# A transformer-like stack of eight layers on eight cores: where GpSimd begins its share of each layer

## The chip, the cores and the metric

The kernel runs on one Trainium2 chip, on 8 cores. Each core works on its own 4 of 32 sequences (256 tokens of 128 features each), and the cores exchange nothing. The metric is the device time of the slowest core in microseconds, as the median of several executions.

A core has five engines with a queue of their own each: TensorE (PE) multiplies matrices into the banks of PSUM, VectorE (DVE) and ScalarE (ACT) work elementwise on SBUF and PSUM, GpSimd (POOL) works elementwise on SBUF alone, and SyncE (SP) issues the transfers. An engine runs its queue in order; the queues wait for one another by semaphores.

## The reference

Eight layers follow one another, and behind each stands a residual and a layer norm:

```python
x = layernorm(x + L0_attn(x)); x = layernorm(x + L0_ffn(x))   # a0, f0
x = layernorm(x + L1_attn(x)); x = layernorm(x + L1_ffn(x))   # a1, f1
x = layernorm(x + L2_attn(x)); x = layernorm(x + L2_ffn(x))   # a2, f2 (8 experts, top 2, and a shared one)
x = layernorm(x + L3_attn(x)); x = layernorm(x + L3_ffn(x))   # a3, f3 (8 experts, top 2)
```

The last attention, a3, has 8 heads of 16 features with biases: `probs = softmax(q @ k.T / sqrt(128))`, `ctx = probs @ v`. The experts of f2 compute `silu(x @ Wg) * (x @ Wu) @ Wd`, those of f3 compute `z = (x @ W1 + b1) * (x @ W2 + b2)`, `o = g * sigmoid(g) * (z @ Wl + bl)` with `g = z @ Wg + bg`, and `o @ W3 + b3`; each takes the two best experts of a router.

## The kernel before, in words

A core's 1024 tokens are 8 tiles of 128. A layer (named a0, f0, a1, f1, a2, f2, a3, f3 as above) takes them in two steps of 4 tiles; a0 and a1 take them in 16 groups of heads. All orders are written out by hand: for every engine a loop over the layers issues the instructions, with `wait_ge` on semaphores ahead of those that need it.

**The layer norm** (`layer_norm`, line 1895) stands on VectorE. Four `bn_stats` read the residual sum `r`, four `bn_aggr` give mean and variance `mv`, then GpSimd computes the inverse standard deviation in two tiny instructions (`inverse_std`, lines 601 and 603), and VectorE applies it in four `tensor_scalar` of 128x128 (line 1907), which write `xres` and count `x_done` up. Between the aggregation and these four a caller can place other VectorE work (`meanwhile`). TensorE turns the new x for the next layer (`turn_x`, line 1167), which waits for `x_done`.

**GpSimd's share** is a loop over the layers (line 630). Each layer opens with `start` (line 373), which waits for the first `bn_stats` of the last layer norm of the layer before. The inverse standard deviation of that layer norm stands ahead of it in the queue, so the layer's first work follows directly behind line 603. This work is: the placed weights of a1 in f0 and of a3 in f1 (`spread`), a memset of `vh` in a1, three *lower parts* in a2 and five in f2 (`lower_part`, line 628), two memsets of `v3` in a3 (line 658), and two lower parts in f3. A lower part is `weight - upper part` for a product whose operands are split in two; TensorE waits for it by `w_lower`, at the start of f2 for three and for the others further on. The upper parts come from ScalarE (line 747).

**The routing** (`route`, line 2143) of f2 and f3 is a chain of tiny VectorE instructions on 128x32 and 128x4 elements. In f2 it stands in two parts ahead of the first product (`product(0, 0, 0)`, line 2229), which frees a bank for TensorE (line 1340), and in a third part ahead of the second one.

**The last attention** takes four units u = 0 to 3 in each step i. For each, TensorE computes the scores (line 1679), VectorE takes the maximum over the heads and subtracts it (`maximum`, lines 2313 and 2315, `sub_done`), ScalarE takes the exponential (line 1083), TensorE sums it (line 1694), VectorE takes the reciprocal (`inverse`, line 2322, `rec`), and GpSimd multiplies the probabilities of the 8 heads by it (line 696, 128x2048), counting `p_done`. For u = 3 VectorE takes 5 heads (line 2326) and GpSimd 3. TensorE's contexts (line 1709) wait for `p_done`; so does `inverse` for u = 2 and 3, which waits for the multiplication two units earlier. In step 0 VectorE also makes the lower parts of q and k of step 1 (`lower_parts`, line 2207, two inputs in SBUF). `values` (line 2305) writes into `v3` and waits until both its memsets are done. In step 1 GpSimd's queue holds also lower parts of f3's weights: two right behind step 0's layer norm and one behind the first multiplication.

**The gates of f3** on VectorE: two products (`gates`, line 2368, one input in PSUM), then the lower parts of z (line 2372, two inputs in SBUF), for which TensorE's gate product (line 1777) waits.

Of the kernel before, what the change touches and what calls it, by code (L numbers as in the profile page):

```python
# [71 lines left out]
def build(nc, d, out):  # L72
# [300 lines left out]
    def start(eng, l):  # L373

        if l != LAYERS[0]:
            eng.wait_ge(common["bn"], (sems[l]["steps before"] - 1) * TPI + 1)
# [197 lines left out]
    def _(pool):  # L574
# [48 lines left out]
        def lower_part(l, n):  # L623

            t = sems[LAYERS[LAYERS.index(l) + 1]]
            w, upper_, lower = SPLIT[l][n]
            pool.wait_ge(t["w_upper"], n + 1)
            pool.tensor_tensor(lower, w, upper_.bitcast(F32), op=ALU.subtract).then_inc(t["w_lower"], 1)

        for l in LAYERS:  # L630
            s = sems[l]
            start(pool, l)
            if l == "a0":
                pool.memset(ones_r[:, :].bitcast(F32), 1.0).then_inc(aug_ready, 1)
                spread("a0", 0)
                pool.wait_ge(x_loaded[0], 16)
            if l in ("a0", "a1"):
                pool.memset(vh, 0.0).then_inc(s["zeroed"], 1)
            if l == "f0":
                spread("a1", 14)  # L640
            if l == "f1":
                spread("a3", 21)

                parts = [ident[0:2 * E2, n * E2:(n + 1) * E2].rearrange("p (e a) -> p e a", a=1).broadcast_to([2 * E2, E2, P])
                         for n in range(2)]
                pool.tensor_tensor(pick_share, parts[0], parts[1], op=ALU.add).then_inc(aug_ready, 1)
            if l == "a2":
                for n in range(3):
                    lower_part(l, n)
            if l == "f2":  # L650
                for n in range(3, len(SPLIT["a2"])):
                    lower_part("a2", n)
            if l == "f3":
                lower_part("a3", 3)
                lower_part("a3", 5)
            if l == "a3":
                for v in v3:
                    pool.memset(v, 0.0).then_inc(s["zeroed"], 1)

            def add_next(b):  # L660

                pool.wait_ge(*x_at(s, b))
                o = b % 2 * S
                pool.tensor_tensor(xs[:, o:o + S - 1], xT[:, o:o + S - 1], xT[:, o + 1:o + S], op=ALU.add)\
                    .then_inc(s["xs_ready"], 1)
                pool.tensor_tensor(xs[:, o + S - 1:o + S], xT[:, o + S - 1:o + S], xT[:, o:o + 1], op=ALU.add)\
                    .then_inc(s["xs_ready"], 1)

            def slot(n):

                if l == "a0" and EARLY <= n + 3 < NG:
                    split(s, n + 3)
                if l == "a0" and n in (LEFT_AT[("x", 2)], LEFT_AT[("x", 3)]):
                    add_next(2 if n == LEFT_AT[("x", 2)] else 3)
                if l == "a0" and 0 <= n - PIECES_FROM - 1 < len(SPLIT[l]):
                    lower_part(l, n - PIECES_FROM - 1)
                if n >= 7 and n % GROUPS == 3:
                    inverse_std_half(s, n // GROUPS - 1)

            def step(i, more):  # L680
                if l == "f2":

                    for j in range(1, E2 + 1):
                        if i and j == 3:
                            inverse_std(s, i - 1)
                        pool.wait_ge(*W(s, "share_evac", i, E2, j))
                        for c, (c0, n) in enumerate(CH2):
                            pool.wait_ge(*W(s, "u_evac", i, 26, 2 + chunk(j, c) + 1))
                            h = h2[(9 * i + j) % 2][0:n, c, :]
                            pool.tensor_tensor(h, h, share2[0:n, j % 2, :], op=ALU.mult).then_inc(s["scaled"], 1)  # L690
                if l == "a3":

                    for u in range(4):
                        pool.wait_ge(*W(s, "rec", i, 4, u + 1))
                        h = OWN3 if u == 3 else 0
                        pool.tensor_tensor(e3[u][:, h:HEADS3, :], e3[u][:, h:HEADS3, :], rden3[:, u % 2, :]  # L696
                                           .rearrange("p (a n) -> p a n", a=1).broadcast_to([P, HEADS3 - h, S]), op=ALU.mult)\
                            .then_inc(s["p_done"], 1)
                        if i == STEPS - 1 and u == 0:
                            lower_part(l, 2)  # L700

            if l == "a0":
                add_next(0)
                add_next(1)
            if l in TURNS:
                for n in range(NG + EARLY):
                    slot(n)
            for i in range(0 if l in TURNS else STEPS):
                step(i, i + 1 < STEPS)
                if l != "f2" or i + 1 == STEPS:  # L710
                    inverse_std(s, i)
                if i == STEPS - 2 and l == "a3":
                    lower_part(l, 0)
                    lower_part(l, 1)

# [1132 lines left out]
    def _(dve):  # L1848
# [46 lines left out]
        def layer_norm(s, i, meanwhile=None):  # L1895

            for t in range(TPI):
                dve.bn_stats(stats[:, t, :], r[:, t, :]).then_inc(s["bn"], 1)
            dve.wait_ge(*W(s, "bn", i, TPI, TPI))
            dve.memset(carrier[:, :], 0.0)  # L1900
            for t in range(TPI):
                dve.bn_aggr(mv[:, t, :], stats[:, t, :]).then_inc(s["agg"], 1)  # L1902
            if meanwhile:
                meanwhile()
            dve.wait_ge(*W(s, "rstd_ready", i, 2, 2))
            for t in range(TPI):
                dve.tensor_scalar(xs_of(i, t, 1), r[:, t:t + 1, :], mv[:, t, 0:1], rstd[:, 1, t:t + 1],  # L1907
                                  ALU.subtract, ALU.mult).then_inc(s["x_done"], 1)
# [387 lines left out]
        def attn3():  # L2296
# [42 lines left out]
            for i in range(STEPS):  # L2339
                more = i + 1 < STEPS  # L2340
                for u in range(4):
                    if u < 3:
                        maximum(i, u + 1)
                    if more:
                        lower_parts(i + 1, (2 * u, 2 * u + 1))
                    inverse(i, u)
                last_probabilities(i)
                resid(i, 0)
                if more:
                    values(i + 1)  # L2350
                    maximum(i + 1, 0)
                else:
                    take_lower(*after("a3", i))
                resid(i, 1)
                dve.wait_ge(*W(s, "resid", i, 2, 4 + 2))
                layer_norm(s, i)

        def ffn3():
            s = sems["f3"]
# [153 lines left out]
```

## Time and profile before

| | |
|---|---|
| median of 3 runs | 780.53 us (780.0 to 782.8) |
| profiled execution | 783.61 us |
| its span, slowest core (5) | 781.8 us |
| spans of the eight cores | 770.6 to 781.8 us |
| PE busy | 665.7 us, 85% |
| DVE busy | 512.8 us, 66% |
| ACT busy | 387.2 us, 50% |
| POOL busy | 231.2 us, 30% |
| chain of waits, by engine | PE 65%, DVE 18%, ACT 6%, issue 6% |

The profile is of one execution; its own time is 3.1 us above the median. "Busy" is the time in which an engine has an instruction running, a stalled one too: an instruction that waits for something inside its own execution looks like a long one. So a group's mean that lies far above its median is worth a look. The rows of a timeline give start, duration, engine, line and operation, and in brackets how long the engine was idle and who released it; "x4" are four merged instructions, whose duration is that of all four together.

### The profile page before, as it was taken

Reading aid. Unit: us, or ns where it says so; the run is one execution under the profiler, and the core shown is the slowest. Engines: PE = TensorE matmul, PEld = TensorE weight load, DVE = VectorE, ACT = ScalarE, POOL = GpSimd, SP = SyncE. Lnnn points to the kernel's source line nnn. Section 1 sums busy time; section 2 is a strip of 40 time slices with the busy share of each in tenths; the row PEclk is TensorE's granted clock in tenths of the full one; section 3 lists DMA queues with packets and bytes.
Section 4 is the critical chain, followed back from the end, with each engine's and each line's share of the span. In section 5 each row is a group of like instructions: output and inputs, shape, how many; then the busy total and the mean of one; then the engine's idle time right before and its main releaser. Section 6 shows DMA issues by size and latency. Waiting matters only on the chain.

```text
span 781.8 us, 10418 instructions; the slowest of 8 cores (770.6 to 781.8 us)
## 1 busy us (share of the span) xinstructions
PE 665.7 (85%) x3724; PEld 476.3 (61%) x3724; DVE 512.8 (66%) x934; ACT 387.2 (50%) x621; POOL 231.2 (30%) x186
## 2 busy tenths in 40 slices
PE   5799989997999974767999999595465999999995
PEld 3566547785666423535775776363353888878884
DVE  4887744325688334387657657897966866687664
ACT  4587785532777543434554555672241433343330
POOL 3156640001000033163663664153685000000000
PEclk9999999997799797698999999798797899999998
DMA  2221000000000080000000000920000000000000
GB/s 62 69 84 31 21 2 1 1 0 1 2 2 3 2 234 2 0 1 0 1 1 0 1 1 7 319 54 1 0 1 0 1 1 1 1 14 1 1 1 13
DMA packets 23493, 18.34 MB, mean 23 GB/s; under 512 B 3801, under 2 KB 22162, under 8 KB 23442
## 3 DMA queue, kind: packets, MB, share of 16 engines
q1 hardware_dynamic: 23442, 17.68, 8.0%
q8 instruction: 30, 0.49, 0.3%
q14 instruction: 21, 0.17, 0.1%
HBM read 17.02 MB, written 0.52 MB: 22 GB/s over the span
## 4 chain that ended last, share of the span: by engine, by line
PE 65%; DVE 18%; ACT 6%; issue 6%; SPq 3%; DMA 1%; POOL 1%; POOLq 0%; DVEq 0%; ACTq 0%
PE banks L1340 15%; PE banks L1373 6%; PE banks L1777 5%; PE banks L1788 5%; PE banks L1615 4%; PE banks L1197 4%; DVE xres L1907 4%; PE banks L1250 4%; PE banks L1797 3%; PE banks L1209 3%; PE banks L1233 2%; SPq L459 2%; DVE neg_max L1954 2%; PE banks L1694 2%; DVE mid L2315 2%
## 5 line engine op out<-in xcount | busy, mean ns | idle before, releaser
L1340 PE MATMUL banks<-xTr,early_r 128*128 128x512 f32 (+1 forms) x368 | 107.9, 413 | 6.8 <-DVE early L2229 6.8
L1954 DVE TENSOR_REDUCE neg_max<-banks 128x4 f32<-128x1024 f32 x64 | 78.3, 1223 | 29.4 <-PE banks L1209 22.7
L690 POOL TENSOR_TENSOR early<-early 128x512 f32<-128x512 f32 (+1 forms) x48 | 71.4, 1513 | 55.4 <-DVE early L2229 43.7
L1340 PEld LDWEIGHTS banks<-xTr,early_r 128*128 128x128 f32 (+1 forms) x368 | 68.5, 191 | 29.1 <-DVE early L2229 7.2
L601 POOL TENSOR_TENSOR rstd<-mv,epsc 128x4 f32<-128x4 f32 x12 | 2.4, 198 | 260.6 <-DVE mv L1902 260.6
L776 ACT ACTIVATE early<-banks 128x1024 f32<-128x1024 f32 x64 | 64.8, 1013 | 5.9 <-PE banks L1233 5.6
L2236 DVE TENSOR_TENSOR early_r<-early,wg_upper 128x512 fp32r<-128x512 f32 (+2 forms) x52 | 43.5, 843 | 35.5 <-ACT wg_upper L1012 35.5
L1197 PE MATMUL banks<-xT,aug 128*128 128x256 f32 x192 | 57.5, 430 | 3.4 <-ACT xT L740 1.9
L1107 ACT ACTIVATE mid<-banks,early 128x512 f32<-128x512 f32 x32 | 22.0, 688 | 74.7 <-PE banks L1340 71.2
L1907 DVE TENSOR_SCALAR xres<-r,mv,rstd 128x128 f32<-128x128 f32 x48 | 44.6, 1007 | 11.2 <-POOL rstd L603 11.2
L1340 PE MATMUL banks<-xTr,w_upper 128*128 128x512 f32 x128 | 43.9, 426 | 7.1 <-DVE mid L2368 6.4
L1209 PE MATMUL banks<-k_p,q_p 64*128 64x256 f32 (+1 forms) x256 | 35.1, 354 | 13.4 <-DVE neg_max L1954 10.7
L696 POOL TENSOR_TENSOR mid<-mid 128x2048 f32<-128x2048 f32 (+1 forms) x8 | 33.4, 4177 | 38.5 <-DVE mid L2322 38.4
L1197 PEld LDWEIGHTS banks<-xT,aug 128*128 128x128 f32 x192 | 37.2, 213 | 11.0 <-ACT xT L740 2.3
L1209 PEld LDWEIGHTS banks<-k_p,q_p 64*128 64x128 f32 (+1 forms) x256 | 21.3, 203 | 35.2 <-issue 16.0
L1373 PE MATMUL banks<-early_r,w_upper 128*128 128x512 f32 x128 | 41.7, 400 | 0.1
L1694 PE MATMUL banks<-mid,ident 128*128 128x256 f32 x128 | 34.4, 429 | 7.4 <-ACT mid L1083 7.3
L2229 DVE TENSOR_TENSOR early<-banks,early 128x512 f32<-128x512 f32 (+2 forms) x52 | 35.5, 683 | 5.9 <-PE banks L1340 5.8
L1003 ACT ACTIVATE early<-banks 128x512 f32<-128x512 f32 (+2 forms) x52 | 31.1, 597 | 13.1 <-PE banks L1340 10.7
L1694 PEld LDWEIGHTS banks<-mid,ident 128*128 128x128 f32 x128 | 27.5, 219 | 15.0 <-ACT mid L1083 9.6
L1250 PE MATMUL banks<-early 128*32 128x256 f32 x512 | 36.5, 405 | 0.0
L609 POOL TENSOR_TENSOR rstd<-mv,epsc 128x2 f32<-128x2 f32 x8 | 1.7, 214 | 117.3 <-DVE mv L1983 117.3
(268 smaller groups left out, 1547.9 us busy)
## 6 DMA issues: line engine op xcount, KB each, us to landing
early<-in_L_ffn_h_wT SPq DMA_DIRECT2D x8, 256.0 KB, 3.1
early<-in_L_ffn_W SPq DMA_DIRECT2D x2, 1024.0 KB
early<-in_L_ffn_Wg SPq DMA_DIRECT2D x2, 1024.0 KB
early<-in_L_ffn_Wl SPq DMA_DIRECT2D x2, 1024.0 KB
mid<-in_L_ffn_Wg SPq DMA_DIRECT2D x1, 1408.0 KB, 9.4
mid<-in_L_ffn_Wu SPq DMA_DIRECT2D x1, 1408.0 KB, 13.1
mid<-in_L_ffn_Wd SPq DMA_DIRECT2D x2, 512.0 KB, 14.6
early<-in_L_ffn_W SPq DMA_DIRECT2D x2, 512.0 KB
```

The costliest lines, as they stand in the source:

```text
L690: pool.tensor_tensor(h, h, share2[0:n, j % 2, :], op=ALU.mult).then_inc(s["scaled"], 1)
L776: act.activation(pT[g % 2][:, 4 * pair:4 * pair + 4, :], banks[:, 0:2, :].rearrange("p b (k q) -> p (b k) q", k=2), ACT.Exp, scale=float(H ...
L1197: ins = pe.matmul(bk[:, j_ * S:(j_ + 1) * S], aug[:, j_, col, :], xT[:, o:o + S], start=True, stop=True)
L1209: ins = pe.matmul(bank[2 + m][:, q * S:(q + 1) * S], q_p[rows_, col, o + q * P:o + (q + 1) * P], k_p[rows_, col, o:o + S], start=True, sto ...
L1250: ins = pe.matmul(bank[4][32 * hh:32 * hh + 32, 0:S], vh[:, b % 2 * 2 + k, HU * j + hh, :], pT[g % 2][:, 2 * hh + k, :], start=(k == 0), s ...
L1340: ins = pe.matmul(to, w[a], x[:, b, :], start=(k == 0), stop=(k == 2))
L1373: ins = pe.matmul(bank[c][:, :], w[a][:, k, c * P:(c + 1) * P], h[part][:, k, :], start=((part, k, a) == (0, 0, 0)), stop=((part, k) == OR ...
L1694: ins = pe.matmul(bank[6 + u % 2][:, 0:S], ident[:, :], e3[u][:, h, :], start=(h == 0), stop=(h == HEADS3 - 1))
L1777: ins = pe.matmul(bank[2 + c][:, :], WGr[a][f][:, e, c * P:(c + 1) * P], z3r[e % 2][:, b, f, :], start=(f == 0 and n == 0), stop=(f == 1 a ...
L1907: dve.tensor_scalar(xs_of(i, t, 1), r[:, t:t + 1, :], mv[:, t, 0:1], rstd[:, 1, t:t + 1], ALU.subtract, ALU.mult).then_inc(s["x_done"], 1)
L1954: dve.tensor_reduce(neg_max[:, g % 2, :, 2 * pair:2 * pair + 2].rearrange("p q b -> p b q"), banks[:, 2:4, :].rearrange("p b (q n) -> p b ...
L2236: dve.tensor_tensor(h2r[1][b][0:n, c, :], h2[b][0:n, c, :], h2r[0][b][0:n, c, :].bitcast(F32), ALU.subtract)\
```

## The change

Four edits, three on GpSimd's queue and one on VectorE's. First, a layer of GpSimd's loop waits for all of `x_done` of the layer before it instead of the first `bn_stats`. Second, the multiplication by `rden3` over 8 heads (u = 0, 1, 2) is issued as two over 4 heads each; the second counts `p_done`. Third, in a3 the two lower parts behind step 0's layer norm wait for that layer norm's `x_done`. Fourth, VectorE's maximum for step 1, u = 1 is issued inside step 0's layer norm, between aggregation and line 1907, instead of behind it.

```diff
@@ GpSimd's loop over the layers
-            start(pool, l)
+            if l != LAYERS[0]:
+                pool.wait_ge(common["x_done"], s["steps before"] * TPI)
@@ a3, in step(i, more)
                     for u in range(4):
                         pool.wait_ge(*W(s, "rec", i, 4, u + 1))
                         h = OWN3 if u == 3 else 0
+                        if not h:
+                            pool.tensor_tensor(e3[u][:, 0:HEADS3 // 2, :], e3[u][:, 0:HEADS3 // 2, :], rden3[:, u % 2, :]
+                                               .rearrange("p (a n) -> p a n", a=1).broadcast_to([P, HEADS3 // 2, S]), op=ALU.mult)
+                            h = HEADS3 // 2
                         pool.tensor_tensor(e3[u][:, h:HEADS3, :], e3[u][:, h:HEADS3, :], rden3[:, u % 2, :]
                                            .rearrange("p (a n) -> p a n", a=1).broadcast_to([P, HEADS3 - h, S]), op=ALU.mult)\
                             .then_inc(s["p_done"], 1)
@@
                 if i == STEPS - 2 and l == "a3":
+                    pool.wait_ge(*W(s, "x_done", i, TPI, TPI))
                     lower_part(l, 0)
                     lower_part(l, 1)
@@ VectorE, attn3
                 for u in range(4):
-                    if u < 3:
+                    if u < 3 and (i, u) != (1, 0):
                         maximum(i, u + 1)
@@
                 dve.wait_ge(*W(s, "resid", i, 2, 4 + 2))
-                layer_norm(s, i)
+                layer_norm(s, i, (lambda: maximum(1, 1)) if more else None)
```

VectorE's queue around step 0's layer norm in a3, before (`mid` holds the probabilities, `rden3` and the contexts; L1907 is the last step of the layer norm, L2313 and L2315 are a maximum and its subtraction, L2322 the reciprocal):

```order
L1902 BN_AGGR mv<-stats 128x2 x4
L1907 TENSOR_SCALAR xres<-r,mv,rstd 128x128 x4
L2313 TENSOR_REDUCE max<-banks 128x256
L2315 TENSOR_TENSOR mid<-banks,max 128x2048
L2322 RECIPROCAL mid<-banks 128x256
L2313 TENSOR_REDUCE max<-banks 128x256
L2315 TENSOR_TENSOR mid<-banks,max 128x2048
```

The same place in the changed kernel, whose line numbers are up to 6 higher:

```order
L1908 BN_AGGR mv<-stats 128x2 x4
L2319 TENSOR_REDUCE max<-banks 128x256
L2321 TENSOR_TENSOR mid<-banks,max 128x2048
L1913 TENSOR_SCALAR xres<-r,mv,rstd 128x128 x4
L2328 RECIPROCAL mid<-banks 128x256
L2319 TENSOR_REDUCE max<-banks 128x256
L2321 TENSOR_TENSOR mid<-banks,max 128x2048
```

One maximum with its subtraction has moved ahead of the four instructions that write x; nothing else changes place.

GpSimd's queue from the same layer norm on, before (L601 and L603 are the inverse standard deviation, L628 lower parts of f3's weights, L696 probabilities):

```order
L603 TENSOR_TENSOR rstd<-rstd,mhalf 128x4
L628 TENSOR_TENSOR early_r<-early,w_upper 128x2048 x2
L696 TENSOR_TENSOR mid<-mid 128x2048
L628 TENSOR_TENSOR early_r<-early,wg_upper 128x2048
L696 TENSOR_TENSOR mid<-mid 128x2048 x2
L696 TENSOR_TENSOR mid<-mid 128x768
```

And in the changed kernel:

```order
L603 TENSOR_TENSOR rstd<-rstd,mhalf 128x4
L628 TENSOR_TENSOR early_r<-early,w_upper 128x2048 x2
L698 TENSOR_TENSOR mid<-mid 128x1024
L701 TENSOR_TENSOR mid<-mid 128x1024
L628 TENSOR_TENSOR early_r<-early,wg_upper 128x2048
L698 TENSOR_TENSOR mid<-mid 128x1024
L701 TENSOR_TENSOR mid<-mid 128x1024
L698 TENSOR_TENSOR mid<-mid 128x1024
L701 TENSOR_TENSOR mid<-mid 128x1024
L701 TENSOR_TENSOR mid<-mid 128x768
```

Nothing moves on GpSimd: three instructions of 2048 elements have become six of 1024, and the first lower part carries a wait for x_done.

## Rows read from the trace of the kernel before

**Rows 1.** One line asked for: line 1907, durations in ns min/median/max.

```profile
L1907 DVE TENSOR_SCALAR xres<-r,mv,rstd x48: 328/340/7405, 158.6 to 778.7; 128x128 f32<-128x128 f32 x48
```

**Rows 2.** Timeline, from f1 into a2: start, duration, engine, line, operation.

```profile
305.08 6.26 POOL L628 TENSOR_TENSOR early_r<-mid,early_r 128x1408 fp32r<-128x1408 f32 x2
305.15 6.79 DVE L1907 TENSOR_SCALAR xres<-r,mv,rstd 128x128 f32<-128x128 f32 x4 [1.40 <-POOL rstd L603]
...
311.99 1.12 PE L1167 MATMUL banks<-ident,xres 128*128 128x128 f32 x4 [3.46 <-DVE xres L1907]
```

**Rows 3.** Timeline, from a2 into f2; the second row is one of the four.

```profile
344.09 8.31 DVE L1907 TENSOR_SCALAR xres<-r,mv,rstd 128x128 f32<-128x128 f32 x4 [1.40 <-POOL rstd L603]
...
344.48 7.41 DVE L1907 TENSOR_SCALAR xres<-r,mv,rstd 128x128 f32<-128x128 f32 x1
...
344.85 6.95 POOL L628 TENSOR_TENSOR mid_r<-mid,w_upper 128x1024 fp32r<-128x1024 f32 x3
...
352.75 0.19 DVE L2158 TENSOR_TENSOR rt<-rt,rs 128x32 f32<-128x32 f32 x1
...
355.82 1.65 PE L1340 MATMUL banks<-xTr,early_r 128*128 128x512 f32 x3 [6.78 <-DVE early L2229]
```

**Rows 4.** Timeline, from f2 into a3.

```profile
488.86 1.84 POOL L658 MEMSET early<- 128x1024 f32 x2
...
494.63 1.11 DVE L1907 TENSOR_SCALAR xres<-r,mv,rstd 128x128 f32<-128x128 f32 x4
...
495.65 0.68 DVE L2305 TENSOR_TENSOR early<-banks,bv 128x512 f32<-128x512 f32 x1
```

**Rows 5.** Timeline, a3 from step 0's layer norm to its last piece.

```profile
543.18 0.74 PE L1679 MATMUL banks<-q,k 64*128 64x256 f32 x8 [1.49 <-DVE mid L2315]
...
546.11 8.96 POOL L628 TENSOR_TENSOR early_r<-early,w_upper 128x2048 fp32r<-128x2048 f32 x2
546.18 9.50 DVE L1907 TENSOR_SCALAR xres<-r,mv,rstd 128x128 f32<-128x128 f32 x4 [1.40 <-POOL rstd L603]
555.59 2.28 DVE L2313 TENSOR_REDUCE max<-banks 128x256 f32<-128x2048 f32 x1
...
560.11 1.75 DVE L2322 RECIPROCAL mid<-banks 128x256 f32<-128x256 f32 x1
...
583.04 1.49 DVE L2326 TENSOR_TENSOR mid<-mid 128x1280 f32<-128x1280 f32 x1
583.09 3.11 POOL L696 TENSOR_TENSOR mid<-mid 128x768 f32<-128x768 f32 x1 [2.98 <-DVE mid L2322]
```

**Rows 6.** Timeline, from a3 into f3.

```profile
594.30 9.55 DVE L1907 TENSOR_SCALAR xres<-r,mv,rstd 128x128 f32<-128x128 f32 x4 [1.40 <-POOL rstd L603]
...
605.19 1.35 DVE L2372 TENSOR_TENSOR mid_r<-mid,mid_r 128x512 fp32r<-128x512 f32 x2
...
608.56 1.05 PE L1777 MATMUL banks<-mid_r,wg_upper 128*128 128x512 f32 x2
```

**Rows 7.** Timeline, from f0 into a1.

```profile
183.88 1.80 POOL L638 MEMSET early<- 128x2048 f32 x1
...
184.65 1.68 DVE L1907 TENSOR_SCALAR xres<-r,mv,rstd 128x128 f32<-128x128 f32 x4
```

**Rows 8.** Timeline, a3 step 0: GpSimd's multiplication and VectorE's lower parts.

```profile
525.38 4.52 POOL L696 TENSOR_TENSOR mid<-mid 128x2048 f32<-128x2048 f32 x1 [2.95 <-DVE mid L2322]
...
525.57 4.88 DVE L2207 SCALAR_TENSOR_TENSOR q<-aug,rows,early 128x512 fp32r<-128x512 f32 x1 [0.27 <-ACT early L990]
530.38 0.74 DVE L2207 SCALAR_TENSOR_TENSOR k<-aug,rows,early 128x512 fp32r<-128x512 f32 x1
```

**Rows 9.** All cores: span and mean granted TensorE clock, as a share.

```profile
core 0: 770.6 us, clock 0.937
...
core 5: 781.8 us, clock 0.923
```

**Rows 10.** A stretch: length, busy time of PE, PEld, DVE, ACT, POOL, granted clock.

```profile
312.00:316.00 4.00, 2.86 (x10) 2.16 (x11) 1.20 (x4) 1.51 (x5) 0.00 (x0) 0.50 0.00 0
```

## The prediction

> **What bounds the kernel now.** I read the page first: TensorE is busy most of the span, but the chain of waits also holds stretches of VectorE, and the group of line 1907 (the last step of each layer norm) has a mean of 1007 ns. Asked for that line alone, the trace shows where this mean comes from: the median is 340 ns and the longest takes 7405 ns [rows 1]. Then I read the timelines around each layer norm. Four of them are stretched, and each time GpSimd runs the subtractions of line 628 beside them: four instructions of line 1907 take 6.79, 8.31, 9.50 and 9.55 us where an undisturbed four take 1.11 [rows 2 to 6]. What starts first holds the other: the four of 305.15 begin 0.07 us behind GpSimd's two of 305.08 and end 0.6 us behind them. The change lets GpSimd begin only when the four are through. So each place is worked out by itself: what the four give back, who was waiting for them, and what GpSimd's later start holds up instead. After = times of this profile as they would be without the shift of what lies ahead.
>
> **Ends of the first three layers.** At the start of layer a1 a memset of 1.80 us lies beside the four, which take 1.68 [rows 7]; behind them they take 1.11 and the maxima behind them follow at once: -0.6. The memset ends by 187.7, and its reader comes about 8 us later. Bounds 0 and -0.6. The copies for a1's and a3's projections move by under 1 us at places where nobody reads them; 0.
>
> **Into a2.** The four end at 306.3 instead of 311.9, but TensorE has its two scores until 308.5 (it waits 3.46 us ahead of its turn of x at 311.99, not more) [rows 2]. So the turn comes at 308.5, ScalarE's copy and first exponential 3.5 earlier. GpSimd's 6.26 us then run to 312.6 beside maxima and copies out of PSUM; VectorE's other instructions there read PSUM and one SBUF input at most, and I find none of that kind held. -3.5; bounds -5.7 (all that the four give back) and -3.
>
> **Into f2.** The four end at 345.2 instead of 352.4, and VectorE comes to the routing. But GpSimd now starts here: 0.45, 0.45 and three of 2.32 (6.95 for three), until about 353.1 [rows 3]. The routing has eight tiny instructions with two inputs in SBUF ahead of the product that TensorE waits for 6.78 us. A two-input instruction of line 2207, 0.74 us when free, takes 4.88 beside a GpSimd multiplication [rows 8]: so I take such instructions as held, the tiny ones too, which no row shows. Before, the second of the routing's (line 2158) stood at 352.75; held until GpSimd is through it stands at 353.1, +0.35. If one passes at each gap, five pass and some 0.2 is won. I take +0.1. If the tiny ones are not held, the product follows 2.75 us behind 345.2, some 6.8 earlier, and the bounds are +0.4 and -6.8.
> The Trainium skill (SBUF — State Buffer, Who interferes with whom) says that a VectorE instruction with two SBUF inputs is blocked by a GpSimd one that reads SBUF, and for its whole length. It makes no exception for small ones; by it the gain here is 0, and the trace agrees for a large one (4.88 us). It also says that the pair is held for one instruction; by that each gap would let one pass. Here the trace differs: one of line 1907 starts at 344.48 and waits 7.41 us, over three gaps of GpSimd's run [rows 3].
>
> **Into a3.** Here the change costs. The two memsets of v3 now run at 488.86 to 490.70, unseen, since VectorE has other work until 495.7 [rows 4]. Behind the four they run 495.8 to 497.6, and the next VectorE instruction (line 2305) waits for both, with the first maximum queued behind it. So 2305 stands at 497.65 instead of 495.65: +2.0. TensorE and ScalarE have nothing to cover it. Bounds +1.8 and +2.1.
>
> **The probabilities in two pieces.** One of 2048 elements costs 4.52; one of 1024 costs 2.32 by line 628's three [rows 3, 8], so two cost +0.1. From the other side: the piece of 768 took 3.11 [rows 5]. I read it as held by VectorE's 1.49 us that started 0.05 ahead of it (3.11-1.4=1.7); were it the piece's own price, 1024 would cost up to 3.4 and two +2.3. In the first step the pieces meet line 2207's pair at 525.57 and 530.38. If the first of them passes between the pieces, the second piece then holds the second one: 527.7+0.7+2.3+0.7=531.4 against 531.1; if not, 530.0+0.7+0.7=531.4. Both give +0.3; only if both pass is it -2. Two other pairs end with a GpSimd multiplication and move by 0.1 at most. I take +0.3, bounds -2 and +2.3.
>
> **The middle of a3.** This is the largest term. The statistics are done at 544.8 (the four start at 546.18 behind a wait of 1.40). The new order puts maximum and subtraction there, 4.52 us by the start at 555.59 and the reciprocal's at 560.11 [rows 5], so they end at 549.4; their scores are there by then, since TensorE has started them at 543.18 and needs 0.74. The four follow, 549.3 to 550.4: VectorE is 9.5+1.4-1.1 = about 10 us ahead of before. But GpSimd isn't. It starts its two lower parts at 550.4 instead of 546.1, and what it has to do from there is a run without a gap: 8.96, then 4.6 (first probabilities), 4.5 (third lower part), 4.6, 4.6, in all 27.3, until 577.7. Then comes the last piece, 3.11 together with VectorE's 1.49 in whatever order they hold one another: 580.9. Before, it ended at 583.09+3.11=586.2, and TensorE's last context waits for it. -5.3; and since VectorE's split of x (two SBUF inputs) can slip in too, 0.7 long, I take -5.0. Bounds: -9.9 if GpSimd were no bound, +1.6 if two pieces cost +2.3 (three pairs are in the run: 6.9-5.3).
>
> **Into f3.** The four end at 595.4 instead of 603.8, so the first gates come at once, but GpSimd's two subtractions now run 595.5 to 604.6, and the lower parts of z (line 2372, two SBUF inputs) are held: the first passes at the gap or at the end, the second ends at 605.9 at the earliest. Before, both ended at 605.19+1.35=606.5 [rows 6]. So VectorE wins 0.6. TensorE has its first products already done and starts the gate at 605.9 instead of 608.56, -2.6. Behind it both engines take turns, and VectorE's routing and outputs stand next. I take -1.2, nearer to VectorE's; the bounds are -0.6 and -2.6.
>
> **The sum**: -0.6 -3.5 +0.1 +2.0 +0.3 -5.0 -1.2 = -7.9. The profiled execution took 783.6, so it would take 775.7; the median of the runs shown, 780.5, lies 3.1 below the profiled one, so the forecast is 772.6, told as 772.5.
>
> **Rivals.**
> A. Tiny instructions slip past GpSimd. For it: each is done in 0.19 us, and no row shows one held. Against: the long one of line 2207 is of the same kind [rows 8]. Then f2 begins 6.8 earlier and the total is 772.6-6.9=765.7.
> B. The pieces are dear (3.4 us for 1024 elements). For it: 3.11 us for 768. Against: VectorE's 0.05 us lead there. The run of a3's second step grows by 6.9 (a gain of 5.0 turns into a loss of 1.9), the first step by 2: 772.6+6.9+2=781.5, slower than before. It decides from a piece of about 3.3 us on: two then cost 2 more than one of 2048, three times in the run and once ahead of it, which is the whole 7.9.
> C. The clock gives it back. The idle time that goes is TensorE's, and the cores with the lower granted clock are the slower ones: 0.937 with 770.6 us, 0.923 with 781.8 [rows 9], 0.8 us for each 0.001. If fewer pauses cost the slowest core 0.010, the 8 us are gone; with 0.015 it is 4 more, 784.6. Against: the rows at the pauses show no higher clock behind them, rather the lower of the two levels (1.2 GHz) behind TensorE's wait in a2: 0.50 from 312 to 316 [rows 10]. The same row speaks for the other sign: with a pause of 3.5 us less, the stretch behind may stay at 2.4 GHz, and 1 to 3 us more are won; that lies in my range.
> D. Half of the gains meet another wait (the a3 run ends no earlier than VectorE's and TensorE's own work plus a stall that I don't see): about 777.5.
>
> **Chances.** Forecast (770 to 776) 0.62, A 0.14, D 0.12, B 0.06, C 0.06. The range 765.5 to 777.5 takes in A and the better part of D. 0.5%, about 3.9 us, is what a measurement of this kernel can tell from no change. Faster by more: forecast, A and most of D, 0.85. Within: B, the rest of D and part of C, 0.10. Slower: the rest of C, 0.05.
>
> **What would show it.** No instruction of line 1907's kind over 0.5 us at the four places; the turn of x in a2 right behind the scores; in f2 tiny instructions of the routing with 2 us and more, and the product hardly earlier; in a3 the first maximum 2 us behind the layer norm; pieces of 2.3 us; GpSimd without a gap from a3's layer norm to its last piece; the lower parts of z held in f3. Wrong it would be if the routing runs through freely (A), if a piece takes over 3 us (B), or if the granted clock of the cores falls by 0.01 and more (C).

## The result, and the profile after

The changed kernel takes 773.69 us (median of 8 runs, 769.8 to 776.9), the kernel before 782.64 us beside it: a ratio of 0.9896, 95% interval 0.9869 to 0.9922, so 1.0% or some 8 us faster. Measured again beside a part of the experiments it gave 0.9886 (0.9865 to 0.9907). The forecast was 772.5 us. The ratios, here and in the table below, leave out executions in a slower state, in which one half of the chip shows a lower granted clock.

The profiled execution took 774.04 us. Its slowest core is core 0, with a span of 772.3 us; before it was core 5 with 781.8 [rows 9]. In the changed kernel every line behind the first edit has moved down: line 1907, the last step of a layer norm, is now line 1913. From the page of the changed kernel, its busy times and the shares of the chain of waits:

```profile
PE 670.3 (87%) x3724; PEld 478.5 (62%) x3724; DVE 496.0 (64%) x934; ACT 387.2 (50%) x621; POOL 233.1 (30%) x192
...
PE 65%; DVE 16%; ACT 6%; issue 5%; POOL 5%; SPq 3%; DMA 1%; POOLq 0%; DVEq 0%; ACTq 0%
```

DVE is busy 16.8 us less than before (512.8) with the same work. The four stretched places of line 1907 alone counted 29.7 us of stalls (34.15 us in the place of four times 1.11); they are gone from line 1913, and a part of them stands in other instructions now. GpSimd, 1% of the chain before, has 5% of it: some of the wait now lies with the work that was put behind.

The same line asked for as in [rows 1], durations in ns min/median/max:

```profile
L1913 DVE TENSOR_SCALAR xres<-r,mv,rstd x48: 336/344/1350, 158.7 to 769.2; 128x128 f32<-128x128 f32 x48
```

The longest has fallen from 7405 ns to 1350. The places of [rows 2 to 6], in the timelines of the changed kernel (start, duration, engine, line, operation, and in brackets the idle time ahead and who ended it). First from f1 into a2:

```profile
304.04 1.12 DVE L1913 TENSOR_SCALAR xres<-r,mv,rstd 128x128 f32<-128x128 f32 x4 [1.40 <-POOL rstd L603]
305.24 6.29 POOL L628 TENSOR_TENSOR early_r<-mid,early_r 128x1408 fp32r<-128x1408 f32 x2 [1.23 <-DVE xres L1913]
...
307.71 0.60 PE L1173 MATMUL banks<-ident,xres 128*128 128x128 f32 x4
```

GpSimd starts 1.23 us after it was ready, behind the four, and TensorE's turn of x has no bracket any more: in [rows 2] TensorE stood idle for 3.46 us ahead of it. Then from a2 into f2, over the routing:

```profile
336.39 0.23 DVE L2164 TENSOR_TENSOR rt<-rt,rs 128x32 f32<-128x32 f32 x1
336.65 7.28 DVE L2165 TENSOR_TENSOR rt<-rt,pref 128x32 f32<-128x32 f32 x1
336.94 6.94 POOL L628 TENSOR_TENSOR mid_r<-mid,w_upper 128x1024 fp32r<-128x1024 f32 x3
...
345.83 0.69 DVE L2235 TENSOR_TENSOR early<-banks,early 128x512 f32<-128x512 f32 x1
346.57 1.49 PE L1346 MATMUL banks<-xTr,early_r 128*128 128x512 f32 x3 [4.81 <-DVE early L2235]
```

One instruction on 128 by 32 elements, 0.19 us elsewhere in this routing, takes 7.28 us. The stall of [rows 3] (7.41) has moved a few instructions down and is nearly as long as it was. Into a3:

```profile
486.22 1.11 DVE L1913 TENSOR_SCALAR xres<-r,mv,rstd 128x128 f32<-128x128 f32 x4
487.40 1.84 POOL L659 MEMSET early<- 128x1024 f32 x2 [6.88 <-DVE xres L1913]
489.44 0.69 DVE L2311 TENSOR_TENSOR early<-banks,bv 128x512 f32<-128x512 f32 x1 [2.10 <-POOL early L659]
```

Line 2311 followed the four without a pause in [rows 4]; now it waits 2.10 us for memsets that GpSimd could have made 6.88 us earlier. The middle of a3, to the end of its last probabilities:

```profile
540.78 2.26 DVE L2319 TENSOR_REDUCE max<-banks 128x256 f32<-128x2048 f32 x1
543.08 2.29 DVE L2321 TENSOR_TENSOR mid<-banks,max 128x2048 f32<-128x2048 f32 x1
545.29 1.11 DVE L1913 TENSOR_SCALAR xres<-r,mv,rstd 128x128 f32<-128x128 f32 x4
546.47 9.03 POOL L628 TENSOR_TENSOR early_r<-early,w_upper 128x2048 fp32r<-128x2048 f32 x2 [4.24 <-DVE xres L1913]
555.45 2.37 POOL L698 TENSOR_TENSOR mid<-mid 128x1024 f32<-128x1024 f32 x1
557.76 2.37 POOL L701 TENSOR_TENSOR mid<-mid 128x1024 f32<-128x1024 f32 x1
560.09 4.54 POOL L628 TENSOR_TENSOR early_r<-early,wg_upper 128x2048 fp32r<-128x2048 f32 x1
...
569.18 2.35 POOL L698 TENSOR_TENSOR mid<-mid 128x1024 f32<-128x1024 f32 x1
569.32 1.76 DVE L2328 RECIPROCAL mid<-banks 128x256 f32<-128x256 f32 x1 [7.24 <-POOL mid L701]
571.50 5.36 POOL L701 TENSOR_TENSOR mid<-mid 128x1024 f32<-128x1024 f32 x2
...
576.91 3.64 PE L1715 MATMUL banks<-mid,early 128*32 128x256 f32 x32 [2.54 <-POOL mid L701]
```

GpSimd stands idle for 4.24 us and then has no gap from 546.47 to 576.86; VectorE waits 7.24 us for it and TensorE's last context starts 0.05 us behind its end. At last f3:

```profile
585.55 1.12 DVE L1913 TENSOR_SCALAR xres<-r,mv,rstd 128x128 f32<-128x128 f32 x4 [1.40 <-POOL rstd L603]
...
590.62 6.19 DVE L2378 TENSOR_TENSOR mid_r<-mid,mid_r 128x512 fp32r<-128x512 f32 x2
...
591.29 4.97 POOL L628 TENSOR_TENSOR early_r<-early,k 128x2048 fp32r<-128x2048 f32 x1
...
596.87 1.22 PE L1783 MATMUL banks<-mid_r,wg_upper 128*128 128x512 f32 x2 [4.20 <-DVE mid_r L2378]
```

**A table by stretch.** From a2's start on, all kernels here write x in fours of line 1913 (1907 before) at the same nine places, so the program is cut at the first of each four. Each entry is the distance between two such starts, in us, read from the timelines of all eight cores of one profiled execution and averaged. a2 reaches from [rows 2]'s place to [rows 3]'s, f2 from there to [rows 4]'s, a3 has two steps, f3 reaches to its last four. The cut has one trap: the maximum that the fourth edit moves (4.6 us with its subtraction) counts in a3's step 0 where it stands ahead of the four and in step 1 where it stands behind them. Kernels that differ in this edit are compared by both steps together.

| kernel | a2 | f2 | a3, step 0 | a3, step 1 | f3 | sum | ratio to before (95%) |
|---|---|---|---|---|---|---|---|
| before | 38.1 | 150.6 | 51.6 | 48.2 | 183.7 | 472.1 | |
| changed | 31.3 | 150.6 | 57.9 | 40.1 | 182.6 | 462.5 | 0.9896 (0.9869–0.9922) |
| changed, again | 31.1 | 150.5 | 58.4 | 40.1 | 182.6 | 462.7 | 0.9886 (0.9865–0.9907) |
| layer_wait_only | 31.0 | 150.6 | 54.1 | 47.9 | 182.3 | 466.0 | 0.9918 (0.9901–0.9935) |
| one_piece | 31.3 | 150.4 | 58.4 | 39.6 | 182.6 | 462.4 | 0.9862 (0.9844–0.9879) |
| max_behind | 31.2 | 150.3 | 54.6 | 40.1 | 182.7 | 458.9 | 0.9819 (0.9803–0.9836) |
| memset_first | 31.5 | 150.3 | 54.9 | 40.3 | 182.6 | 459.6 | 0.9821 (0.9798–0.9844) |
| max_and_memset | 31.0 | 150.8 | 52.2 | 40.2 | 182.5 | 456.7 | 0.9796 (0.9773–0.9819) |
| parts_behind_routing | 31.2 | 149.4 | 57.9 | 40.2 | 182.5 | 461.0 | 0.9862 (0.9839–0.9885) |
| third_part_last | 31.3 | 150.6 | 58.2 | 35.8 | 182.3 | 458.2 | 0.9846 (0.9823–0.9869) |
| all_three | 31.2 | 149.1 | 55.8 | 36.3 | 182.9 | 455.3 | 0.9803 (0.9781–0.9826) |
| parts_in_gap | 30.9 | 150.6 | 58.4 | 31.4 | 182.3 | 453.6 | 0.9761 (0.9734–0.9788) |
| four_edits | 31.0 | 150.7 | 52.7 | 37.4 | 182.4 | 454.1 | 0.9770 (0.9754–0.9785) |
| six_edits | 31.0 | 149.3 | 52.6 | 36.7 | 182.4 | 452.0 | 0.9756 (0.9743–0.9770) |

The stretch ahead of a2 is left out: its end lies between 293 and 307 us on the eight cores of one execution (changed, again), with a mean between 298.7 and 301.6 that follows no edit. That scatter is most of what makes two ratios of like kernels differ by 0.002. The sum's difference agrees with the ratio to about 2 us in every row (changed: 9.6 us by the sum, 8.1 and 8.9 by the ratios).

### The profile page after: what moved, and what is told of

It is laid out like the page before. It is cut to its first block, busy times and chain, and to the rows that moved or that the text cites. A ratio compares the mean times of both kernels' runs of the same rounds, so it can differ in the third digit from the quotient of the medians.

```text
span 772.3 us, 10425 instructions; the slowest of 8 cores (759.2 to 772.3 us)
## 1 busy us (share of the span) xinstructions
PE 670.3 (87%) x3724; PEld 478.5 (62%) x3724; DVE 496.0 (64%) x934; ACT 387.2 (50%) x621; POOL 233.1 (30%) x192
## 4 chain that ended last, share of the span: by engine, by line
PE 65%; DVE 16%; ACT 6%; issue 5%; POOL 5%; SPq 3%; DMA 1%; POOLq 0%; DVEq 0%; ACTq 0%
PE banks L1346 14%; PE banks L1379 6%; PE banks L1783 5%; PE banks L1794 5%; PE banks L1203 5%; PE banks L1621 5%; PE banks L1256 4%; PE banks L1803 4%; PE banks L1215 3%; PE banks L1239 2%; SPq L459 2%; POOL early_r L628 2%; DVE neg_max L1960 2%; ACT early L782 2%; DVE max L2319 1%
## 5 line engine op out<-in xcount | busy, mean ns | idle before, releaser
L691 POOL TENSOR_TENSOR early<-early 128x512 f32<-128x512 f32 (+1 forms) x48 | 71.4, 1511 | 54.9 <-DVE early L2235 45.3
L601 POOL TENSOR_TENSOR rstd<-mv,epsc 128x4 f32<-128x4 f32 x12 | 2.4, 198 | 257.3 <-DVE mv L1908 257.3
L1009 ACT ACTIVATE early<-banks 128x512 f32<-128x512 f32 (+2 forms) x52 | 31.1, 597 | 14.0 <-PE banks L1346 12.2
L1239 PE MATMUL banks<-q_p,k_p 64*128 64x256 f32 (+1 forms) x256 | 31.4, 323 | 4.5 <-ACT early L782 4.0
L2390 DVE SCALAR_TENSOR_TENSOR mid<-banks,early,mid 128x512 f32<-128x512 f32 x32 | 24.0, 751 | 14.8 <-PE banks L1794 12.6
```

The costliest lines, as they stand in the source:

```text
L1239: ins = pe.matmul(bank[m][:, half * S:(half + 1) * S], k_p[rows_, col, o + half * P:o + (half + 1) * P], q_p[rows_, col, o:o + S], start=T ...
```

## The experiments

The theory at this point: the layer norms give back what was forecast; f2 keeps its stall because tiny instructions are held too; in a3 three things cost (the late memsets, the maximum ahead of the layer norm, the lower parts inside GpSimd's run without a gap). Its rivals: the losses are the clock's or the pieces'.

**layer_wait_only**: the kernel before with the first edit alone (wait ahead of every layer's work on GpSimd).

```diff
-            start(pool, l)
+            if l != LAYERS[0]:
+                pool.wait_ge(common["x_done"], s["steps before"] * TPI)
```

> The kernel before with the first edit alone (GpSimd's layers wait for all of x_done; in a3 nothing is changed). Theory: -0.6 (a1) -3.5 (a2) +0.1 (f2) +2.0 (memsets of v3) -1.2 (f3) = -3.2 us against before, -5 where TensorE's clock stays high in a2; step 0's layer norm in a3 keeps its four at 9.5 us. Rival (the first edit is the whole gain): -8 us.

Measured: 6.4 us faster than before, where 3.2 was expected (5 with a higher clock in a2). This one edit makes all of a2's and f3's gain and costs 2.6 us at a3's start. So the other three edits together are worth 3.5 us (466.0 to 462.5): 7.8 won in a3's second step, 3.8 lost in the first.

**one_piece**: the second edit undone, each probability in one instruction of 2048 elements.

```diff
-                        if not h:
-                            pool.tensor_tensor(e3[u][:, 0:HEADS3 // 2, :], ...)
-                            h = HEADS3 // 2
```

> The changed kernel with its probabilities in one multiplication of 2048 elements again (the second edit undone). Theory (what is held is held for the whole instruction, and two pieces cost 0.15 us more than one): in a3's step 0 the pair of line 2207's kind is held once for 4.5 us instead of twice for 2.1, so nothing is lost, and GpSimd's run in step 1 is 0.4 us shorter: 0.3 to 0.8 us faster than the changed kernel, 9 us faster than before. Rival (the pieces let VectorE in earlier): 1 to 2 us slower than the changed kernel.

Measured: 0.1 us in the sum (0.5 less in a3's second step), though its ratio is lower than the changed kernel's by 0.0024 to 0.0034, with intervals that overlap; it rests on two executions. The surplus lies in no stretch that the edit touches. That the pieces aren't dear is shown: 2.37 and 2.37 us for two halves in the timeline above, 4.52 for one of 2048 in [rows 8].

**max_behind**: the fourth edit undone, so the maximum and subtraction of (1, 1) stand behind step 0's layer norm again.

```diff
-                    if u < 3 and (i, u) != (1, 0):
+                    if u < 3:
...
-                layer_norm(s, i, (lambda: maximum(1, 1)) if more else None)
+                layer_norm(s, i)
```

> The changed kernel with the maximum of step 1, u = 1 behind the layer norm again (the fourth edit undone). Theory (from a3's layer norm on, GpSimd's run without a gap sets the end, and it starts when x is done): x is done at 543.4 of the changed profile instead of 546.4, so the run ends 3 us earlier and the kernel is 2 to 3 us faster than the changed one, although VectorE's maxima come 1.3 us later. Rival (the early maximum is what won a3's 5 us): 3 to 4.5 us slower than the changed kernel.

Measured: 3.6 us less in the sum. Step 0 is 3.3 shorter and step 1 not longer. The timeline of this kernel:

```profile
538.61 1.12 DVE L1913 TENSOR_SCALAR xres<-r,mv,rstd 128x128 f32<-128x128 f32 x4 [1.40 <-POOL rstd L603]
539.64 2.28 DVE L2319 TENSOR_REDUCE max<-banks 128x256 f32<-128x2048 f32 x1
539.80 9.03 POOL L628 TENSOR_TENSOR early_r<-early,w_upper 128x2048 fp32r<-128x2048 f32 x2 [1.23 <-DVE xres L1913]
541.96 2.29 DVE L2321 TENSOR_TENSOR mid<-banks,max 128x2048 f32<-128x2048 f32 x1
```

The two instructions of line 2319 and 2321 take 4.57 us and fill a pause of 1.40: the layer norm comes 3.1 later, and with it GpSimd's run, which is what ends the step. So in the changed kernel this edit is a pure loss. Beside layer_wait_only this kernel has the second and third edits, and its second step takes 40.1 us against 47.9. The second edit is worth nothing there (one_piece), so the 7.8 us are the third edit's: the wait for x_done ahead of the two lower parts.

**memset_first**: v3's two memsets ahead of GpSimd's new wait in a3.

```diff
+            if l == "a3":
+                start(pool, l)
+                for v in v3:
+                    pool.memset(v, 0.0).then_inc(s["zeroed"], 1)
             if l != LAYERS[0]:
                 pool.wait_ge(common["x_done"], s["steps before"] * TPI)
...
-            if l == "a3":
-                for v in v3:
-                    pool.memset(v, 0.0).then_inc(s["zeroed"], 1)
```

> The changed kernel with the two memsets of v3 ahead of the new wait, behind the old one. Theory (VectorE's values wait for them): line 2305 follows the layer norm at once, 2.0 to 2.1 us faster than the changed kernel, about 10 us faster than before. Rival (what VectorE gets earlier there is lost again in step 0, which TensorE or the slower clock bounds): 0 to 0.5 us.

Measured: step 0 is 3.0 us shorter. The first instruction behind the layer norm (line 2312 here, 2311 in the changed kernel) again follows the four with no wait. 2.3 of it appears on every core (57.2 against 54.9), the rest on the cores that had a lower clock in the changed kernel (below).

**max_and_memset**: max_behind and memset_first together.

> The changed kernel with maximum(1, 1) back behind the layer norm and with v3's two memsets ahead of GpSimd's new wait. Read by stretches between layer norms as means over the eight cores, each alone shortened a3's first step by about 3 us (57.9 to 54.6 and 54.9). Theory (they are two separate delays): together 6 us less in that step, 51.7, ratio to before about 0.981. Rival (both only bring back one and the same thing, for instance the higher clock): together no more than 3.3 us, the step stays at 54.6, ratio 0.985.

Measured: step 0 takes 52.2, 5.7 less. The two are separate delays, and the rival, that both bring back one thing, has fallen. Step 0 is then within 0.6 us of the kernel before.

**parts_behind_routing**: GpSimd's lower parts of f2 wait for the routing's shares.

```diff
+                pool.wait_ge(*W(s, "shares", 0, 2, 2))
```

> The changed kernel; GpSimd's five lower parts of f2 wait until the routing of step 0 is through (its shares are there). Theory (one tiny instruction of the routing with two SBUF inputs is held 7.3 us behind GpSimd's run): line 2165 takes 0.2 us, the first product comes 7 us earlier, GpSimd's parts then hold up to two of line 2242's instructions: 5 to 6.5 us faster than the changed kernel. Rival (w_lower or the held line 2242 takes it back): 0 to 2 us.

Measured: only 1.2 us less in f2, where 5 to 6.5 was expected. The rival was right: the held product takes it back. In its timeline:

```profile
339.04 0.19 DVE L2167 TENSOR_REDUCE rs<-rt 128x4 f32<-128x32 f32 x1
339.26 0.19 DVE L2168 TENSOR_TENSOR rt<-rt,rs 128x32 f32<-128x32 f32 x1
...
343.49 8.84 DVE L2243 TENSOR_TENSOR early_r<-early,wg_upper 48x512 fp32r<-48x512 f32 x1
343.56 7.00 POOL L628 TENSOR_TENSOR mid_r<-mid,w_upper 128x1024 fp32r<-128x1024 f32 x3
...
352.38 0.79 PE L1622 MATMUL banks<-wg_upper 48*128 48x512 f32 x1 [5.77 <-DVE early_r L2243]
```

The routing passes freely (0.19 us for each), which shows that its stall in the changed kernel was GpSimd's doing. But a later VectorE instruction with two inputs in SBUF, the second of line 2243, is held for 8.84 us (over GpSimd's three and the 1.25 us of its next), and TensorE waits 5.77 for it. At both places tried, these 7 us of GpSimd's work hold some instruction of VectorE that TensorE waits for.

**third_part_last**: a3's third lower part behind the last probabilities of step 1.

```diff
-                        if i == STEPS - 1 and u == 0:
+                        if i == STEPS - 1 and u == 3:
```

> The changed kernel; the third lower part of f3 (4.54 us) stands behind GpSimd's last piece in a3 instead of in the middle of its run. Theory (this run is the bound): TensorE's last context comes 4 to 5 us earlier, and the lower part fits into the idle time ahead of the layer norm: 4 to 5 us faster than the changed kernel. Rival (VectorE or TensorE bounds a3's second step): 0 to 1 us.

Measured: step 1 is 4.3 us shorter, f3 not longer. The part of 4.54 us leaves GpSimd's run and the step ends earlier by its length: the run is the bound.

**all_three**: memset_first, parts_behind_routing and third_part_last together.

> The changed kernel with the memsets of v3 first, f2's parts behind the routing and the third part behind the last piece. Theory (three places behind one another in time, so the gains add): 2 + 6 + 4.5 = 12.5 us faster than the changed kernel, some 20 us faster than before. Rival (they hide behind one another): 8 us or less.

Measured: 7.3 us less in the sum. The expectation's 12.5 had counted f2 in full; in a3 it gave 6.0 where the parts gave 3.0 and 4.3. That is the rival's size, 8 us or less.

**parts_in_gap**: the lower parts 0 and 1 (9.03 us) behind step 0's last probabilities, where GpSimd is idle, with no wait of their own.

```diff
+                        if i == STEPS - 2 and u == 3:
+                            lower_part(l, 0)
+                            lower_part(l, 1)
...
-                if i == STEPS - 2 and l == "a3":
-                    pool.wait_ge(*W(s, "x_done", i, TPI, TPI))
-                    lower_part(l, 0)
-                    lower_part(l, 1)
```

> The changed kernel, with GpSimd's first two lower parts of a3 (9.03 us for the two) issued right behind the last probabilities of a3's first step, where GpSimd stands idle until the statistics (in the changed kernel's trace from about 530 to 540.7 us), and not behind that step's layer norm. Theory (GpSimd's run without a gap from 546.5 to 576.9 is what ends a3): the run then begins with the second step's first probabilities at about 547.5 and ends some 7 to 8 us earlier; the two parts lie beside instructions of VectorE that read PSUM and are held by nothing. 6 to 8 us faster than the changed kernel, ratio to before about 0.980. Rival (VectorE's own row of maxima, subtractions and reciprocals is as late): under 3 us, ratio about 0.987. Other rival (the two parts delay the layer norm's statistics): the wait ahead of line 1913 grows over 1.4 us and half of the gain goes.

Measured: the second step takes 31.4 us, 8.7 less; the kernel 762.49 us. Its timeline:

```profile
530.74 9.02 POOL L628 TENSOR_TENSOR early_r<-early,w_upper 128x2048 fp32r<-128x2048 f32 x2
541.41 1.01 POOL L603 TENSOR_TENSOR rstd<-rstd,mhalf 128x4 f32<-128x4 f32 x1
...
545.47 1.11 DVE L1912 TENSOR_SCALAR xres<-r,mv,rstd 128x128 f32<-128x128 f32 x4
...
548.33 2.36 POOL L698 TENSOR_TENSOR mid<-mid 128x1024 f32<-128x1024 f32 x1 [5.91 <-DVE mid L2327]
```

The two parts end at 539.76, ahead of GpSimd's inverse standard deviation (541.41), and no instruction of VectorE is stretched beside them. Those that lie there have one input in PSUM. The probabilities start 1.8 us behind the reciprocal's start, and not 8.8 as in the changed kernel.

**four_edits** (max_behind, memset_first, parts_in_gap, and the third part last) and **six_edits** (with parts_behind_routing and one_piece besides).

> Maximum(1, 1) behind the layer norm, memsets ahead of the wait, the first two lower parts of a3 in GpSimd's idle time behind the first step's probabilities, the third behind the last probabilities. Theory (delays add up: 3.3 + 2.8 us in the first step, 7 to 8 us in the second): a3's two steps take 84 to 85 us in the place of the changed kernel's 98, the kernel is 13 to 14 us faster than the changed one, ratio to before about 0.970. Rival (a3's second step is bound by VectorE as soon as GpSimd is free): the second step stays at 36 us, ratio 0.976.

> The four edits before, and f2's lower parts behind the split shares (line 2243's instruction then waits for them in the place of the routing: 1.2 us less in f2 in that trial), and each probability again in one instruction of 2048 elements (two pieces took 4.7 us where one took 4.5: 0.1 to 0.2 us less for each of six). Theory: 1.5 to 2 us faster than the four edits, ratio to before about 0.968. Rival (pieces let VectorE's pair of line 2213 through earlier, one piece holds it longer): f2's gain alone or less, 0 to 1 us.

Measured: a3 takes 90.1 us in four_edits and 89.8 in parts_in_gap, where 84 to 85 was expected, and the ratio is 0.977 in the place of 0.970. The edits don't add up: the rival, with about 36 us for the second step and 0.976, came nearer. Two rows of four_edits:

```profile
536.53 1.12 DVE L1913 TENSOR_SCALAR xres<-r,mv,rstd 128x128 f32<-128x128 f32 x4 [3.06 <-POOL rstd L603]
...
564.61 1.76 DVE L2328 RECIPROCAL mid<-banks 128x256 f32<-128x256 f32 x1 [5.78 <-PE banks L1700]
```

With the first step shorter, the lower parts end too late for the statistics, and the four wait 3.06 us in the place of 1.40. And in step 1 it is now TensorE's sums (line 1700) that VectorE waits for: maximum, ScalarE's exponential, TensorE's sum and reciprocal form a chain, and the maximum ahead of the layer norm had given it a lead. How much that lead is worth isn't shown. Step 1 takes 31.4 us in parts_in_gap and 37.4 in four_edits, but step 0 takes 58.4 and 52.7, as the maximum is counted on the other side of the cut, and two more edits differ. Counted from the end of one layer norm's statistics to the end of the next, step 1 takes 34.4 us in parts_in_gap and 38.2 in four_edits, and between 35.1 and 41.2 in the latter by the core's granted clock. So while GpSimd's run is the bound the fourth edit loses 3.3 us; once it isn't, the traces suggest that it wins some of them back in step 1, and no run separates this from the clock. six_edits is 2.1 us shorter than four_edits between f2's start and a3's end, as expected by the theory, and its sum is the lowest; its ratio and those of four_edits and parts_in_gap can't be told apart. parts_in_gap with the memsets first, the maximum left inside, wasn't run; it is the open candidate.

## Why the prediction was right, and where its sizes were not

- **a1** (-0.6): the four take 1.11 us and not 1.68 [rows 7]. The stretches don't resolve it.
- **The copies for a3's projection, in f1** (0, "at places where nobody reads them"): misjudged. Nobody reads them, but they stand ahead of an inverse standard deviation in GpSimd's queue. That comes later now, and the four behind it wait longer, before (first row) and after:

```profile
288.11 1.11 DVE L1907 TENSOR_SCALAR xres<-r,mv,rstd 128x128 f32<-128x128 f32 x4 [2.39 <-POOL rstd L603]
```

```profile
288.60 1.12 DVE L1913 TENSOR_SCALAR xres<-r,mv,rstd 128x128 f32<-128x128 f32 x4 [3.54 <-POOL rstd L603]
```

  The way from the four before to these is 13.8 us on every core before and 14.5 to 14.6 on every core of every kernel with the first edit, 0.7 longer. Whether it reaches the end is lost in the scatter ahead of a2.
- **a2** (-3.5): mis-sized. The stretch lost 6.9 us. TensorE no longer waits ahead of the turn of x, as forecast. But the granted clock behind it changed too: the term counted the pause alone, and the clock's part stood in the text only as a possible 1 to 3 us more. These are windows of 14 us from TensorE's turn of x on (311.99 before, 307.71 after), columns as in [rows 10], first of the kernel before (core 5), then of the changed one (core 0):

```profile
312.00:326.00 14.00, 10.39 (x29) 6.36 (x30) 3.84 (x10) 3.79 (x11) 0.00 (x0) 0.50 0.00 0
```

```profile
307.70:321.70 14.00, 9.46 (x58) 7.02 (x57) 6.36 (x18) 7.74 (x17) 5.45 (x3) 1.00 0.00 0
```

  In about the same busy time TensorE has 58 matmuls in the place of 29: 1.00 is 2.4 GHz, 0.50 is 1.2. Over all of a2 the eight cores had a granted clock of 0.81 on average before and 0.92 after. Before, core 0 alone had 0.92 there; its a2 took 35.8 us, 2.3 less than the mean of 38.1. By that one core, an estimate, 2.3 us of the 6.9 are the clock's, and some 4.5 the pause's and its followers'; no run separates them. The mean clock of a stretch is a rough guide, too: in the changed kernel the three cores with 0.89 took 30.9 us for a2 and the two with 0.95 took 31.8, so it matters what runs while the clock is low.
- **f2** (+0.1): right, 0.0, and by its mechanism: a tiny instruction of two SBUF inputs held for 7.28 us. Rival A falls.
- **a3's start** (+2.0): right in kind, 2.10 us in the row. Undoing it gave 3.0: 2.3 on every core, and the rest on the three cores whose clock was lower.
- **The pieces** (+0.3): right that they cost next to nothing; no run resolves the sign. In step 0 the first of VectorE's pair came in at the gap between the pieces, and the second piece, 2.80 us in the place of 2.36, then held the second of the pair. They take 2.86 and 2.83 us where 4.88 and 0.74 stood in [rows 8], and from the start of GpSimd's first piece to the pair's end it is 5.66 us and was 5.74. The piece of 768 takes 1.80 us where VectorE does not meet it (at 575.06), as the prediction had read it out of the 3.11. Rival B falls.

```profile
520.73 2.86 DVE L2213 SCALAR_TENSOR_TENSOR q<-aug,rows,early 128x512 fp32r<-128x512 f32 x1
522.99 2.80 POOL L701 TENSOR_TENSOR mid<-mid 128x1024 f32<-128x1024 f32 x1
523.51 2.83 DVE L2213 SCALAR_TENSOR_TENSOR k<-aug,rows,early 128x512 fp32r<-128x512 f32 x1
```

- **The middle of a3** (-5.0): the working put the layer norm 3.1 us later and the end of GpSimd's run 5 us earlier, in the table's terms +5.4 for step 0 with memsets and pieces, and -8.1 for step 1. Measured: +6.4 and -8.1. The path is the one forecast: from the start of its lower parts to the last piece GpSimd took 30.4 us, forecast 30.5. Step 0's surplus goes with the clock: on the cores with 0.83 in that step it took 57.2 us (+5.6), on those with 0.80 it took 59.1. So 1.9 us were given back on three of eight cores, which is rival C in small. As a whole C falls: the mean granted clock of the eight cores is 0.930 before and after, and that of the slowest core 0.923 both times. D falls too, as a3's second step ended with GpSimd's run and no other wait.
- **Into f3** (-1.2): right, -1.0. Of the lower parts of z the first comes in at the gap of GpSimd's two (at 591.3) and takes 1.26 us, the second takes 5.01 and ends 0.5 us behind GpSimd.

The sum was -7.9, of it -7.3 from a2 on, where the stretches show -9.6; the ratios give -8.1 and -8.9. The term that was mis-sized is a2's, by 3.4 us, as its clock's part was not in the sum; against it stand a3's first step, 1.0 too low, and f1's wait, 0.7, which was put at nothing. That the median came within 1.2 us of the forecast is in part luck: the errors have both signs, and the stretches show more than the ratios do. What the prediction did not see is that the second step's gain could have been twice as large (48.2 to 31.4 us in parts_in_gap, 40.1 in the changed kernel, both with the maximum ahead): it named GpSimd's run as the bound, and didn't ask why the run had to begin where it did.

## What to carry to other kernels

When two engines hold one another, moving one behind the other removes the stall only where nothing of the same kind follows; list what the held engine does next, down to its smallest instructions, and look for a stretch in which it works from PSUM alone. When an engine has a run without a gap that ends on the path, filling another engine's pauses was worth nothing here: shorten the run or begin it in the idle time ahead. And then measure edits together again, since those that gave 3.0, 3.3 and 4.3 us one by one gave nothing on top of parts_in_gap (90.1 us for a3 against 89.8).

## What the runs showed of the hardware

**Being small does not help, and a gap in GpSimd's run helps only in some places.** Three times, all at f2's lower parts, a VectorE instruction waited through several GpSimd instructions that follow one another at once: 7.41 us in [rows 3], 7.28 us for a two-input one on 128 by 32 elements (0.19 us when free), 8.84 us for one on 48 by 512. In other places it came in at the first gap: the first of line 2213's pair between two pieces (2.86 us), the first of line 2378's between two lower parts (1.26 us). The Trainium skill (SBUF — State Buffer, Who interferes with whom) says that the shared pair is taken for the length of one instruction. The last two cases agree with it; in the first three the wait was that of three GpSimd instructions or more, and the size of the held one made no difference. What decides between the two is open.

**The granted clock changes with the pauses, and one program shows both.** The same four_edits program took 35.15 us for a3's second step on the two cores with a granted clock of 0.97 there, and 39.5 on three with 0.80 to 0.85. Where the changed kernel's first step of a3 had 0.80 and not 0.83, it took 1.9 us more. In a2, where a pause went, the mean went from 0.81 to 0.92 and the stretch gained 6.9 us; how much of this is the clock's is the estimate above.
